# Projecting the second layer's queries transposed, rotating them there, and a new order of items

## The chip, the cores and the metric

The kernel runs on one core of a Trainium2 chip. The metric is the device time of one execution in microseconds. TensorE (PE; its weight loads are the row PEld), VectorE (DVE), ScalarE (ACT), GpSimd (POOL) and SyncE (SP, which here only issues DMAs) each work through an instruction list of their own and meet at semaphores.

## The reference, cut to what matters

Two cross-attention layers run over a batch of 16, each with 256 rows of 128 channels and a context of 64 rows. The first layer (linear attention over the context beside a windowed softmax over the row's own sequence) is not touched except that its items move in the order. The second layer is:

```python
q = (decoder_query @ Wq).reshape(B, Sq, H, Dh)        # H = 16 heads, Dh = 64
k = (encoder_key_value @ Wk).reshape(B, Skv, H, Dh)
v = (encoder_key_value @ Wv).reshape(B, Skv, H, Dh)
q = rope(q)                                           # x1, x2 = x[..., 0::2], x[..., 1::2]
k = rope(k)                                           # x1*cos - x2*sin, x2*cos + x1*sin
scores = einsum('bhqd,bhkd->bhqk', q / sqrt(Dh), k)
attn = softmax(where(mask, scores, -1e9))
y = layernorm(decoder_query + (attn @ v).reshape(B, Sq, H * Dh) @ Wo)
```

## The kernel before, in words

Each batch goes through four stages, L (load), A (projections of layer one, in three bf16 parts), B (attention of layer one, with K and P items for the keys and values of layer two) and C (layer two). The stages are software-pipelined: in step s of 19, stage L works on batch s, A on batch s-1, B on s-2, C on s-3. So steps 3 to 15 hold all four, step 16 holds A, B and C, step 17 B and C, and step 18 C alone.

Within a step the work is cut into items, and the list `ORDER` (line 88) fixes by hand in which order every engine emits its part of them; an item is `name:j`, with j one of the two tiles of 128 rows. There is no scheduler at run time: an instruction waits for its semaphore and all behind it on its engine wait too. Items that TensorE fills use a ring of 8 PSUM banks of 128x512 (`RING`, line 100) in turn; the ninth item of the ring waits until the first one's bank is drained.

The queries of layer two before: `C.q0` and `C.q1` (line 586) take one tile j of x1 as the stationary operand and 512 columns of the weights as the moving one, in three matmuls (`mm3`, lines 416 to 420: values and weights are held as an upper and a lower part). The bank holds 128 rows of x by 512 query columns. VectorE multiplies it by the cosine (line 771) and in two strided halves by the sine (line 777) into `qa` and `qb`, GpSimd adds the two (line 994), TensorE transposes the sum with four transposes (`C.t0`, `C.t1`, line 595), ScalarE copies it out of PSUM to `qT` (line 727), and `C.s0`, `C.s1` (lines 604 and 606) make the scores against the block-diagonal keys `kbd`. Then follow maximum (912), subtraction (919), exponential (731), sum and reciprocal (926, 929), the product with the reciprocal on GpSimd (999), transposes `C.p0`, `C.p1` (613, 735), and the product with the values `C.y` (621), its normalization (933 to 942, 1004, 946) and the output (1007, 1010).

Lines that the steps below also touch: `A.qk` (line 476: six matmuls with 256 columns), the window scores `B.s`, `B.d` (lines 852, 859), `L.norm` (793, 986, 796), `A.xT` (799 to 807), `A.lo` (817), `P.k0` and `P.k1`, which run in every second step with the mask products of lines 837 and 838, `K.kT` (683 to 688), which copies the rotated keys into the diagonal blocks of `kbd`, and the loads of constants `load_last` (line 331).

Of the kernel before, what the change touches and what calls it, by code (L numbers as in the profile page):

```python
# [35 lines left out]
ALU = mybir.AluOpType  # L36
# [4 lines left out]
S = 64  # L41
# [14 lines left out]
class Batch:  # L56
# [46 lines left out]
    "C.q0", "C.q1", "C.t0", "C.t1", "C.s0", "C.s1", "C.p0", "C.p1", "C.y")]  # L103
# [77 lines left out]
def build(nc, x, ctx, mask, norm_w, wq, wkv, wqf, wkf, wwin, wout, w1q, w1k, w1v, w1o, gamma, beta,  # L181
          tab_ident, tab_window, tab_blocks, tab_rope, tab_big, out, scratch):
    es = ExitStack()
    with es:
# [24 lines left out]
        cosq, sinq = sb("cosq", [128, NJ, HD1]), sb("sinq", [128, NJ, HD1])  # L209
# [47 lines left out]
        cosk, sink = sb("cosk", [128, HD1]), sb("sink", [128, HD1])  # L257
        coskm, sinkm = sb("coskm", [128, HD1]), sb("sinkm", [128, HD1])
# [7 lines left out]
        qa, qb = sb("qa", [128, 2, 512]), sb("qb", [128, 2, 512])  # L266
        qT = sb("qT", [128, 2, 4, 128])
# [31 lines left out]
        c_qr = sem("c_qr")  # L299
# [10 lines left out]
        def _(sp):  # L310
# [101 lines left out]
        def _(pe):  # L412
# [43 lines left out]
            def emit(st):  # L456
                for name, j in ORDER:
# [133 lines left out]
                    if name in ("C.t0", "C.t1"):  # L591
                        i = int(name[-1])
                        pe.wait_ge(c_qr, b.tile(2, j, i + 1))
                        for k in range(4):
                            last = tr(r[:, 128 * k:128 * k + 128], qa[:, i, 128 * k:128 * k + 128], ident[:, :])  # L595
# [491 lines left out]
```

## Time and profile before

| | |
|---|---|
| median of 3 runs | 681.38 us (681.19 to 682.7) |
| time of the profiled execution | 683.75 us |
| its span, first to last instruction | 681.9 us |
| PE busy | 601.0 us, 88%, 6077 matmuls |
| DVE busy | 598.5 us, 88%, 1560 instructions |
| ACT busy | 343.7 us, 50%, 713 instructions |
| POOL busy | 244.9 us, 36%, 283 instructions |
| granted TensorE clock | 0.996 of full speed |

The span is what the trace covers; 1.85 us lie around it. Busy times of different engines overlap. A matmul's recorded time contains a latency that overlaps with the next one, so what a matmul costs a busy TensorE is read from start to start, and the same holds for DVE, where a 128x512 instruction is recorded with 0.68 us and the next starts 0.60 us after it.

### The profile page before, as it was taken

The numbers are of one execution on the slowest core, as the hardware profiler recorded it, in microseconds if no ns is written. First come the engines' busy times: TensorE is split into PE (matmuls) and PEld (weight loads), VectorE is DVE, ScalarE is ACT, GpSimd is POOL, SyncE is SP. The second block draws the span as 40 slices with busy tenths as digits, with TensorE's granted clock in tenths as the row PEclk, the third lists the DMA queues.
The fourth block names the chain that finished last, engine by engine and source line by source line (L and its number), as shares of the span: only waits on it lengthen the run. The fifth ranks groups of instructions, "written<-read, shape, count | busy, mean of one in ns | idle before, by whom it ended". The sixth has DMA issues, their size and how long they took to land.

```text
span 681.9 us, 16717 instructions
## 1 busy us (share of the span) xinstructions
PE 601.0 (88%) x6077; PEld 501.7 (74%) x6077; DVE 598.5 (88%) x1560; ACT 343.7 (50%) x713; POOL 244.9 (36%) x283
## 2 busy tenths in 40 slices
PE   1637899999999999999999999999999999999975
PEld 0525677886878777886878777886878777887854
DVE  6428898999989998999989998999989998999873
ACT  1214554654646554654646554654646554655532
POOL 7102133334243433334242433344242433344343
PEclk9999999999999999999999999999999999999998
DMA  4181726253635326253635326253635326251010
GB/s 131 52 173 46 125 67 105 70 82 84 102 81 91 62 70 105 74 78 83 103 79 92 62 70 106 74 77 84 102 83 85 66 64 111 60 81 40 6 37 8
DMA packets 126518, 54.05 MB, mean 79 GB/s; under 512 B 83046, under 2 KB 123238, under 8 KB 125670
## 3 DMA queue, kind: packets, MB, share of 16 engines
q1 hardware_dynamic: 126438, 52.99, 39.9%
q8 instruction: 50, 0.82, 0.6%
q14 instruction: 30, 0.25, 0.1%
HBM read 28.32 MB, written 16.25 MB: 65 GB/s over the span
## 4 chain that ended last, share of the span: by engine, by line
DVE 68%; PE 13%; issue 10%; SPq 3%; ACT 2%; POOL 2%; DMA 1%; DVEq 0%; POOLq 0%; ACTq 0%
DVE mx L852 10%; DVE pw L859 9%; DVE qb L777 6%; DVE mx L912 6%; DVE qa L771 5%; DVE pex L919 5%; DVE lsum L926 4%; PE ring L621 3%; DVE lo L817 2%; DVE comb L885 2%; PE ring L551 2%; DVE xs L796 1%; PE ring L613 1%; DVE rest L813 1%; DVE rden L876 1%
## 5 line engine op out<-in xcount | busy, mean ns | idle before, releaser
L994 POOL TENSOR_TENSOR qa<-qa,qb 128x512 f32<-128x512 f32 x64 | 81.4, 1277 | 163.8 <-DVE qb L777 163.8
L999 POOL TENSOR_TENSOR pex<-pex,rsum 128x512 f32<-128x512 f32 x64 | 66.2, 1045 | 144.4 <-DVE rsum L929 144.1
L709 ACT ACTIVATE pt<-ring 128x512 f32<-128x512 f32 x128 | 74.1, 602 | 36.3 <-PE ring L544 36.3
L852 DVE TENSOR_REDUCE mx<-ring 128x4 f32<-128x512 f32 x128 | 85.1, 675 | 3.1 <-PE ring L527 2.6
L859 DVE TENSOR_TENSOR pw<-ring,mx 128x512 f32<-128x512 f32 x128 | 86.5, 676 | 1.1
L544 PE MATMUL ring<-ident,pw 128*128 128x128 f32 x512 | 75.7, 274 | 0.2 <-DVE pw L859 0.2
L621 PE MATMUL ring<-vo,pT 128*128 128x128 f32 x512 | 65.1, 281 | 7.2 <-DVE kb L777 4.0
L621 PEld LDWEIGHTS ring<-vo,pT 128*128 128x128 f32 x512 | 61.5, 195 | 10.6 <-DVE kb L777 5.3
L606 PEld LDWEIGHTS ring<-kbd,qT 128*128 128x128 f32 x512 | 67.3, 192 | 2.0
L606 PE MATMUL ring<-kbd,qT 128*128 128x128 f32 x512 | 67.4, 275 | 0.0
L544 PEld LDWEIGHTS ring<-ident,pw 128*128 128x128 f32 x512 | 57.9, 141 | 2.1 <-DVE pex L919 1.5
L727 ACT COPY qT<-ring 128x512 f32<-128x512 f32 x64 | 37.5, 587 | 43.1 <-PE ring L595 43.1
L731 ACT ACTIVATE pex<-pex 128x512 f32<-128x512 f32 x64 | 40.6, 634 | 28.7 <-DVE pex L919 28.7
L527 PEld LDWEIGHTS ring<-kst,qst 112*128 112x128 bf16 x512 | 40.2, 98 | 16.5 <-issue 0.8
L702 ACT ACTIVATE wt<-ring,ones_col 128x512 f32<-128x512 f32 x64 | 40.6, 685 | 22.6 <-PE ring L537 22.6
L527 PE MATMUL ring<-kst,qst 112*128 112x128 bf16 x512 | 50.4, 221 | 0.0
L524 PE MATMUL ring<-window,ident 128*128 128x512 bf16 x128 | 49.7, 388 | 0.0
L777 DVE TENSOR_TENSOR qb<-ring,sinq 128x256 f32<-128x256 f32 x128 | 47.6, 412 | 0.0
L735 ACT COPY pT<-ring 128x512 f32<-128x512 f32 x64 | 37.5, 587 | 17.9 <-PE ring L613 17.9
L595 PE MATMUL ring<-ident,qa 128*128 128x128 f32 x256 | 40.0, 279 | 6.3 <-POOL qa L994 5.6
L912 DVE TENSOR_REDUCE mx<-ring 128x8 f32<-128x512 f32 x64 | 43.4, 679 | 2.1 <-PE ring L606 2.1
L771 DVE TENSOR_TENSOR qa<-ring,cosq 128x512 f32<-128x512 f32 x64 | 43.5, 679 | 1.8 <-PE ring L420 1.8
(163 smaller groups left out, 1381.1 us busy)
## 6 DMA issues: line engine op xcount, KB each, us to landing
vo<-vpair SPq DMA_DIRECT2D x32, 256.0 KB, 3.5
kst<-stack SPq DMA_DIRECT2D x16, 480.0 KB, 7.0
qst<-stack SPq DMA_DIRECT2D x64, 96.0 KB, 4.2
kst<-stack SPq DMA_DIRECT2D x16, 288.0 KB, 4.8
stack<-hi SPq DMA_DIRECT2D x48, 80.0 KB, 2.1
stack<-hi SPq DMA_DIRECT2D x48, 64.0 KB, 2.0
stack<-mid SPq DMA_DIRECT2D x32, 80.0 KB, 2.1
xa<-in_x SPq DMA_DIRECT2D x16, 128.0 KB, 2.3
```

What stands on the lines that cost most here:

```text
L527: last = mm(r[:, 128 * k:128 * k + 128], qst[p][0:KS, h, j, :, :].rearrange("r e t -> r (e t)"), kst[p][0:KS, h, 128 * j:128 * j + 128], s ...
L544: last = tr(r[:, 128 * k:128 * k + 128], pw[:, 4 * g + k, :], ident[:, :])
L606: last = mm(r[:, 128 * k:128 * k + 128], qT[:, i, k, :], kbd[p][:, 4 * i + k, :], start=False, stop=k == 3)
L621: last = mm(r[:, 0:128], pT[:, k // 4, k % 4, :], vo[p][:, k, :], start=k == 0, stop=k == PAIRS - 1)
L709: nc.scalar.activation(pt[:, 4 * g:4 * g + 4, :].rearrange("r h t -> r (h t)"), r, ACT.Exp, scale=float(HD0) ** -0.5).then_inc(ring_draine ...
L771: v.tensor_tensor(out=dst_a.rearrange("t (h d) -> t h d", d=HD1), in0=src.rearrange("t (h d) -> t h d", d=HD1), in1=cos.broadcast_to([n, h ...
L777: last = v.tensor_tensor(out=d4[:, :, :, e], in0=s4[:, :, :, 1 - e], in1=c4[:, :, :, e].broadcast_to([n, heads_n, HD1 // 2]), op=ALU.mult)
L852: v.tensor_reduce(out=mx[:, 4 * g:4 * g + 4], in_=r.rearrange("t (h r) -> t h r", r=128), axis=AX.X, op=ALU.max).then_inc(b_max, 1)
L859: last = v.tensor_tensor(out=pw[:, 4 * g:4 * g + 4, :], in0=ring[:, bank, :].rearrange("t (h r) -> t h r", r=128), in1=top, op=ALU.subtract)
L912: v.tensor_reduce(out=mx1[:, 8 * i:8 * i + 8], in_=r.rearrange("t (h s) -> t h s", s=S), axis=AX.X, op=ALU.max).then_inc(c_max, 1)
L994: g.tensor_tensor(out=qa[:, i, :], in0=qa[:, i, :], in1=qb[:, i, :], op=ALU.add).then_inc(c_qr, 1)
L999: g.tensor_tensor(out=pex[:, i, :].rearrange("t (h s) -> t h s", s=S), in0=pex[:, i, :].rearrange("t (h s) -> t h s", s=S), in1=rs, op=ALU ...
```

## The change

- `C.q0` to `C.q3` replace `C.q0`, `C.q1` and `C.t0`, `C.t1`. An item now takes two blocks of 128 weight columns as the stationary operand and all 256 rows of the batch as the moving one (two times `mm3` with 256 columns), so that the bank holds two pairs of heads by 256 rows, already transposed. All four wait for both tiles of x1.
- The columns of Wq and Wk are permuted on the host, so that within a pair of heads the even dimensions fill the first 64 partitions and the odd ones the last 64.
- ScalarE copies the two halves of the bank with the partitions exchanged to `qs` (two 64x512 copies an item), GpSimd multiplies `qs` by the transposed sine, VectorE multiplies the bank by the transposed cosine into `qT` (one 128x512 instruction, after ScalarE's copies), GpSimd adds. `C.s0` waits for the sums of q0 and q1, `C.s1` for those of q2 and q3.
- `K.kT` fills `kbd` with two 128-partition activations that scale by a selector, in place of two 64-partition copies; the clearing of `kbd` at the start is gone.
- The keys' rotation works on the permuted layout, with tables of 128 columns; the tables loaded are larger (`cosT`, `sinT` 128x256, `cosk`, `sink` 128 wide, `sel`).
- `ORDER` is another list for all stages.

```diff
-    A.xT:0 C.q0:0 B.lin0:0 B.lin1:0 B.s0:0 B.s1:0 A.qk:0 B.d0:0 A.rest:0 A.enc:0 P.v0:1 B.d1:0 C.q1:0 P.v1:1
...
+    B.s0:0 A.xT:0 B.d0:0 C.q0:0 B.lin0:0 B.lin1:0 B.s1:0 B.s2:0 B.d1:0 L.load:0 C.q1:0 B.d2:0 A.qk:0 A.rest:0
+    B.t0:0 A.enc:0 B.s3:0 A.load:0 C.q2:0 A.mid:0 B.d3:0 C.q3:0 A.vw:0 A.emid:0 B.t1:0 C.s0:0 A.lo:0 C.d0:0
+    A.elo:0 B.t2:0 C.e0:0 A.w0:0 B.lpv:0 B.lin0:1 B.s0:1 A.w1:0 B.t3:0 B.s1:1 C.n0:0 B.d0:1 P.v0:1 C.s1:0
+    B.lin1:1 C.d1:0 C.e1:0 B.d1:1 B.pv:0 B.s2:1 P.v1:1 B.t0:1 C.n1:0 B.d2:1 C.p0:0 B.s3:1 C.s0:1 B.d3:1
+    B.t1:1 C.d0:1 B.t2:1 C.p1:0 P.k0:0 C.s1:1 C.d1:1 B.lo:0 C.e0:1 B.t3:1 C.n0:1 B.o:0 C.e1:1 C.n1:1
+    B.norm:0 B.lpv:1 B.pv:1 P.k1:0 A.hi:0 C.y:0 C.p0:1 B.lo:1 A.w2:0 B.cT:0 C.p1:1 B.o:1 B.norm:1 L.norm:1
+    A.rd:0 P.v2:1 P.v3:1 C.fin:0 B.op:0 C.y:1 B.cT:1 K.vo:1 K.kT:1 B.op:1 B.xT:0 B.xT:1 C.fin:1
...
-                load(2, qa[:, :, :], w1q.rearrange("c (a n) -> c a n", a=2))
-                load(2, cosq[:, :, :], tab_rope[0].rearrange("(j t) d -> t j d", t=128))
-                load(2, sinq[:, :, :], tab_rope[1].rearrange("(j t) d -> t j d", t=128))
+                load(2, qT[:, 0:4, :].rearrange("c k t -> c (k t)"), w1q)
+                load(2, cosT[:, :], tab_rope_t[0])
+                load(2, sinT[:, :], tab_rope_t[1])
+                load(2, sel[:, :], tab_sel)
...
+                        if n == 0:
+                            for k in range(NJ):
+                                drained(pe, ring_drained, st.last, "B.xT", k)
+                        xU, xL = (a[p][:, :, :].rearrange("c j t -> c (j t)") for a in (x1U, x1L))
+                        for k in range(2):
+                            cols = slice(256 * n + 128 * k, 256 * n + 128 * k + 128)
+                            last = mm3(r[:, T * k:T * k + T], w1q_r[:, 0, cols], w1q_r[:, 1, cols], xU, xL)
                         last.then_inc(ring_filled[bank], 1)
...
-                        drained(pe, ring_drained, st, f"C.t{i}", j, own=bank)
+                        pe.wait_ge(c_qr, b.at(4, 2 * i + 2))
...
-                            last = cp(kbd[p][q, :, q], r[q, :].rearrange("d (k s) -> d k s", s=S))
+                            last = nc.scalar.activation(kbd[p][:, :, S * e:S * e + S], r.rearrange("d (k s) -> d k s", s=S), ACT.Identity,
+                                                        scale=sel[:, e:e + 1])
...
+                        wait(act, c_qr, b.at(4, n + 1) - 2)
+                        for e in range(2):
+                            last = cp(qs[64 * e:64 * e + 64, n % 2, :], r[64 - 64 * e:128 - 64 * e, :])
+                        last.then_inc(c_qs, 1)
...
-                        rope(qa[:, i, :], qb[:, i, :], r, cosq[:, j:j + 1, :], sinq[:, j:j + 1, :], 128, ring_drained[bank])
+                        cos = cosT[:, :].rearrange("d (a t) -> d a t", a=1).broadcast_to([128, 2, T])
+                        v.tensor_tensor(out=qT[:, 2 * n:2 * n + 2, :], in0=r.rearrange("d (k t) -> d k t", t=T), in1=cos,
+                                        op=ALU.mult).then_inc(ring_drained[bank], 1)
...
-                        g.tensor_tensor(out=qa[:, i, :], in0=qa[:, i, :], in1=qb[:, i, :], op=ALU.add).then_inc(c_qr, 1)
+                        pool.wait_ge(c_qs, b.at(4, n + 1))
+                        g.tensor_tensor(out=part, in0=part, in1=sin, op=ALU.mult).then_inc(c_qp, 1)
                         drained(pool, ring_drained, st, name, j)
+                        pool.wait_ge(c_qp, b.at(4, n + 1))
+                        g.tensor_tensor(out=qT[:, 2 * n:2 * n + 2, :], in0=qT[:, 2 * n:2 * n + 2, :], in1=part, op=ALU.add).then_inc(c_qr, 1)
```

## Rows read from the trace of the kernel before

**Rows 1.** The page, busy time and share of the span of each engine.
```profile
PE 601.0 (88%) x6077; PEld 501.7 (74%) x6077; DVE 598.5 (88%) x1560; ACT 343.7 (50%) x713; POOL 244.9 (36%) x283
```

**Rows 2.** The page, the chain that ended last, share of the span by engine.
```profile
DVE 68%; PE 13%; issue 10%; SPq 3%; ACT 2%; POOL 2%; DMA 1%; DVEq 0%; POOLq 0%; ACTq 0%
```

**Rows 3.** Busy time by engine in two neighbouring steps: stretch, length, each engine, clock.
```profile
313.85:350.83 36.98, 34.16 (x367) 28.50 (x365) 34.03 (x93) 19.69 (x43) 12.80 (x15) 1.00 0.44 86
350.83:390.50 39.67, 38.45 (x392) 32.38 (x391) 37.93 (x102) 22.50 (x48) 15.34 (x17) 1.00 0.42 80
```

**Rows 4.** Waits of DVE in these two steps: in total, times, longest.
```profile
DVE xs L796 <- POOL rstd L986: 1.6, 2, 0.8
DVE zn L946 <- POOL rstd L1004: 0.9, 1, 0.9
DVE x L893 <- PE ring L579: 0.3, 1, 0.3
```

**Rows 5.** DVE in order of time: start, duration, line; query items that open steps.
```profile
83.85 0.68 DVE L771 TENSOR_TENSOR qa<-ring,cosq 128x512 f32<-128x512 f32 x1
...
313.85 0.68 DVE L771 TENSOR_TENSOR qa<-ring,cosq 128x512 f32<-128x512 f32 x1
314.45 0.74 DVE L777 TENSOR_TENSOR qb<-ring,sinq 128x256 f32<-128x256 f32 x2
315.11 1.27 DVE L852 TENSOR_REDUCE mx<-ring 128x4 f32<-128x512 f32 x2
...
651.96 0.69 DVE L771 TENSOR_TENSOR qa<-ring,cosq 128x512 f32<-128x512 f32 x1 [0.16 <-PE ring L420]
```

**Rows 6.** PE in order of time, one step: A.qk, C.t, C.q and what follows each.
```profile
314.25 0.37 PE L418 MATMUL ring<-xnU,wq_r 128*128 128x256 f32 x1
...
315.04 0.33 PE L490 MATMUL ring<-ctxT,wkf_s 128*128 128x64 f32 x2
...
325.77 0.61 PE L595 MATMUL ring<-ident,qa 128*128 128x128 f32 x4
326.21 0.60 PE L544 MATMUL ring<-ident,pw 128*128 128x128 f32 x4
...
327.06 0.48 PE L418 MATMUL ring<-w1q_r,x1U 128*128 128x512 f32 x1
...
327.84 1.05 PE L484 MATMUL ring<-wwin_s,xnT 128*128 128x128 f32 x8
```

**Rows 7.** Groups of instructions, shapes apart: busy, mean ns of one, idle before.
```profile
L999 POOL TENSOR_TENSOR pex<-pex,rsum 128x512 f32<-128x512 f32 x64 | 66.2, 1045 | 144.4 <-DVE rsum L929 144.1
L731 ACT ACTIVATE pex<-pex 128x512 f32<-128x512 f32 x64 | 40.6, 634 | 28.7 <-DVE pex L919 28.7
L727 ACT COPY qT<-ring 128x512 f32<-128x512 f32 x64 | 37.5, 587 | 43.1 <-PE ring L595 43.1
L687 ACT COPY kbd<-ring 64x512 f32<-64x512 f32 x32 | 18.6, 581 | 21.2 <-PE ring L516 21.1
```

**Rows 8.** One line's instructions: duration ns min/median/max, first and last start.
```profile
L994 POOL TENSOR_TENSOR qa<-qa,qb x64: 1264/1277/1288, 85.3 to 663.2; 128x512 f32<-128x512 f32 x64
L817 DVE TENSOR_TENSOR lo<-rest,mid x16: 679/1198/1200, 26.4 to 592.7; 128x512 bf16<-128x512 f32 x16
L838 DVE TENSOR_SCALAR sinkm<-sink,mcol x8: 249/1080/1083, 73.2 to 608.1; 128x64 f32<-128x64 f32 x8
```

**Rows 9.** All engines in order of time: a POOL instruction with a DVE instruction inside.
```profile
325.36 1.05 POOL L999 TENSOR_TENSOR pex<-pex,rsum 128x512 f32<-128x512 f32 x1 [2.68 <-DVE rsum L929]
...
325.75 1.20 DVE L817 TENSOR_TENSOR lo<-rest,mid 128x512 bf16<-128x512 f32 x1
```

**Rows 10.** DVE waiting in step 1 for the last loads; the page's GB/s by slices.
```profile
49.47 0.69 DVE L745 CAST w1k_r<-qb 128x1024 fp32r<-128x1024 f32 x1 [11.29 <-DMA beta_s<-in_L_xattn_ln_beta]
```
```profile
GB/s 131 52 173 46 125 67 105 70 82 84 102 81 91 62 70 105 74 78 83 103 79 92 62 70 106 74 77 84 102 83 85 66 64 111 60 81 40 6 37 8
```

**Rows 11.** PE in the last step: its first query item and its last product.
```profile
650.98 0.47 PE L418 MATMUL ring<-w1q_r,x1U 128*128 128x512 f32 x1
...
673.29 3.42 PE L621 MATMUL ring<-vo,pT 128*128 128x128 f32 x16 [0.77 <-ACT pT L735]
```

More of the change, by code:

```diff
@@ L583, in emit @@
                         tr(r[:, 0:128], x1[p][:, j, :], ident[:, :]).then_inc(ring_filled[bank], 1)
-                    if name in ("C.q0", "C.q1"):
-                        i = int(name[-1])
-                        drained(pe, ring_drained, st.last, "B.xT", j, own=bank)
-                        cols = slice(512 * i, 512 * i + 512)
-                        mm3(r, x1U[p][:, j, :], x1L[p][:, j, :], w1q_r[:, 0, cols], w1q_r[:, 1, cols]).then_inc(ring_filled[bank], 1)
[L591 to L595, printed above, removed]
+                    if name in ("C.q0", "C.q1", "C.q2", "C.q3"):
+                        n = int(name[-1])
+                        if n == 0:
[5 more added lines that the diff above has]
+                            last = mm3(r[:, T * k:T * k + T], w1q_r[:, 0, cols], w1q_r[:, 1, cols], xU, xL)
                         last.then_inc(ring_filled[bank], 1)
@@ L765, in _, with rope @@
             last.then_inc(consts, 1)
-            dve.wait_ge(cleared, 17)
-            def rope(dst_a, dst_b, src, cos, sin, n, done):
-                heads_n = src.shape[-1] // HD1
-                v.tensor_tensor(out=dst_a.rearrange("t (h d) -> t h d", d=HD1), in0=src.rearrange("t (h d) -> t h d", d=HD1),
-                                in1=cos.broadcast_to([n, heads_n, HD1]), op=ALU.mult)
-                s4 = src.rearrange("t (h i two) -> t h i two", two=2, i=HD1 // 2)
-                d4 = dst_b.rearrange("t (h i two) -> t h i two", two=2, i=HD1 // 2)
-                c4 = sin.rearrange("t a (i two) -> t a i two", two=2)
-                for e in range(2):
-                    last = v.tensor_tensor(out=d4[:, :, :, e], in0=s4[:, :, :, 1 - e],
-                                           in1=c4[:, :, :, e].broadcast_to([n, heads_n, HD1 // 2]), op=ALU.mult)
+            dve.wait_ge(cleared, 15)
+            def rope(dst_a, dst_b, src, cos, sin, done):
+                pairs = lambda a: a.rearrange("s (k d) -> s k d", d=2 * HD1)
+                v.tensor_tensor(out=pairs(dst_a), in0=pairs(src), in1=cos.broadcast_to([128, 4, 2 * HD1]), op=ALU.mult)
+                for o in range(2):
+                    this, other = slice(HD1 * o, HD1 * o + HD1), slice(HD1 * (1 - o), HD1 * (1 - o) + HD1)
+                    last = v.tensor_tensor(out=pairs(dst_b)[:, :, this], in0=pairs(src)[:, :, other],
+                                           in1=sin[:, :, this].broadcast_to([128, 4, HD1]), op=ALU.mult)
                 last.then_inc(done, 1)
@@ L974, in _ @@
                     n += 1
+            pool.wait_ge(cleared, n)
             pool.wait_ge(consts, 1)
```

75 lines of the change are left out of this document (36 added, 39 removed).

## The prediction

> **What bounds the kernel now.** I read the page's busy shares first, and they do not decide: PE and DVE are both busy 88% of the span [rows 1]. The chain that ended last decides: 68% of it runs through DVE and 13% through PE [rows 2]. Next I cut out two neighbouring steps, from the first query item of one to that of the next but one. They last 36.98 and 39.67 us (the second has the keys' rotation P.k), 76.65 together, 38.3 a step, and DVE is busy for 34.03 + 37.93 = 71.96 of them [rows 3]. It waits by name only 1.6 us for the reciprocal root in L.norm, 0.9 for the one in C.fin, and 0.3 for PE [rows 4]; the remaining 1.9 us are short gaps. So DVE goes from one instruction to the next nearly all the time. PE's records give 72.61 busy in the same stretch, but with latencies that overlap. Adding up PE's items start to start (their kinds and counts in the step, by spacings like those of [rows 6]) I get 34.9 us a step, against 38.3. PE is the second engine, by some 3 us a step, and ACT (42.2 in two steps) and POOL (28.1) are far off [rows 3].
>
> The first step with queries opens at 83.85, the last, step 18, at 651.96 [rows 5]: 15 steps in 568.1 us, 37.9 each. What the change does per step counts 15 times; the start and the last step are added by themselves.
>
> **DVE.** Before, a query item costs from 313.85 to 315.11 = 1.26 us: 0.60 for the cosine product, 0.66 for the two halves of the sine product [rows 5]. After, the cosine product alone stays, 128x512 out of PSUM with a table from SBUF as before. Four items a step either way. Removed: 4 x 0.66 = **2.64 us a step**. The keys' rotation keeps three instructions of the same sizes: nothing. The mask products of lines 837 and 838 get 128 columns for 64, in every second step: under 0.2 us, left out.
>
> **PE.** An item of 3 matmuls with 512 columns costs 327.06 to 327.84 = 0.78 us; four transposes cost 325.77 to 326.21 = 0.44 [rows 6]. Four of each are 4.88 us a step. The new item has six matmuls with 256 columns and a weight load each, which is just what A.qk has: 314.25 to 315.04 = 0.79 [rows 6]. Four are 3.16. Removed: 1.72 us, and PE comes down to 33.2. As DVE comes down to about 35.7 (38.3 - 2.64) with its waits, PE stays second, and its saving shows only as slack.
>
> **ACT.** Four copies of 587 ns go, eight of 64x512 come, at the 581 ns of line 687 [rows 7]: +2.3 us on an engine at 21.1 of 38.3. Covered, as long as nothing behind waits: the copies are queued among the exponentials of B.t and C.e, and the cosine product on DVE and both GpSimd instructions wait for them. K.kT has two activations on 128 partitions for two copies on 64; the trace has 128x512 activations at 634 ns [rows 7], so 0.1 us more, hidden.
>
> **POOL.** Each item gets a product beside the sum. The sum takes 1277 ns [rows 8]; a product with a broadcast operand 1045 [rows 7]. The sine has a full row for each column, so I take 1277, nearest in shape: +5.1 us a step, from 14.1 to 19.2, half the step. POOL has the room.
>
> But a busy POOL holds up DVE. `lo` (line 817) takes 679 ns at its shortest and 1198 at the median, `sinkm` (line 838) 249 and 1080 [rows 8]. Both are SBUF to SBUF, and in the timeline the long `lo` starts at 325.75 inside a GpSimd product that ends at 326.41 and finishes 0.54 us after that end [rows 9]: it stood still until POOL was through. POOL's own sum keeps to 1264 to 1288 [rows 8]. Now `lo` loses 0.52 us a step and `sinkm` 0.83 in every second, some 0.95 a step. If hits grow with POOL's busy time, 14.1 to 19.2, it is 1.3: **+0.4 us a step**. The bounds: none hit (-0.95), or two instructions more, each behind a whole GpSimd one (+2.6). In the new order A.lo stands right behind C.q3 and C.s0, when POOL works off q2 and q3, and that keeps me above zero.
>
> The Trainium skill (SBUF — State Buffer, Who interferes with whom) says that a DVE instruction with two SBUF inputs, or in a two-port mode, and a GpSimd instruction block each other fully, whichever came first going on. By that rule the PSUM-reading instructions, most of DVE's, are immune and only `lo`, `xs`, `xn`, the mask products and the like are exposed. The trace agrees for `lo` and `sinkm`.
>
> **The order and the new waits.** C.q0 needs both tiles of x1, the last results of the step before; s0:0, A.xT and d0 stand between on DVE (some 3 us), more than PE's 0.79 and ACT's 1.2. I walked the new list by hand with the durations above, from the start of C.q0 on PE: q1 is full at 3.0, copied at 4.2, its sum at 7.0; PE comes to C.s0:0 at 8.1. q3 is full at 6.7, its sum is out at 12.3; C.s1:0 comes at 12.6. So no stall, but little to spare, and DVE may stand some tenths at C.q3 for the copies. The wait of 0.9 us in C.fin may go, because C.fin now has B.op between, the one in L.norm stays. Between -0.9 and +2 a step for all this; I take 0, as the two small ones cancel.
>
> Sum a step: -2.64 + 0.40 + 0 = -2.24, times 15 = **-33.6 us**.
>
> **Start.** DVE waits 11.29 us for the last constants in step 1 [rows 10]. Ahead of them stand 192 KB more: 128 for the sine and cosine tables, 64 for those of the keys. At the 173 GB/s of that slice [rows 10] this is 1.1 us; one more issue, fewer short rows. Between 0 and 2, I take **+1**. The cleared `kbd` costs nothing now, because the first loads come later.
>
> **Last step.** C runs alone, and its latency counts. Before: the first query matmul at 650.98, the last product over at 676.7, 25.7 us [rows 11]. After: fill 0.8, copies 1.2 and then GpSimd in a row, 2 x 1.28 an item: sums at 4.7, 7.3, 9.9 and 12.4. C.s1:0 until 13.8; maximum, subtraction, exponential, sum with 0.6 to 0.7 each and the reciprocal until 17.2; GpSimd's product (1.04) 18.3; p1:0, then C.s1:1 until 20.2; the same chain again until 24.7; transposes and copy 26.1, and the last product with its 3.4 us: 29.6. **+4** (0 to 6).
>
> **Total**: -33.6 + 4 + 1 = -28.6. The span of the profiled execution, 681.9, becomes 653.3 (its own time 683.75 becomes 655.1); it lies 0.5 above the median of the runs, and 681.38 - 28.6 = **652.8 us**. The forecast's own range is 644 to 661.
>
> **Rivals.**
> 1. The new order also hides waits. If DVE's named waits, 1.4 a step, go and the collisions do not grow, a step saves 4.04: 681.4 - 60.6 + 5 = 626. PE with 33.2 a step would stand just below, at 34.3. Half of the way from the forecast gives 639, which is the price I take. For: nearly nothing but DVE's list bounds it. Against: the wait in L.norm stands as it was, and PE at 34.9 of 38.3 and DVE at 36 of 38.3 a step are seldom free of each other.
> 2. The collisions grow to their upper part, or the copies come late: a step saves 1.0, and -15 + 5 gives 671. For: [rows 9] shows the mechanism, POOL gets 36% more work. By the skill's rule of the exclusive lock (SBUF — State Buffer, Who interferes with whom) it is a question of which instruction of either engine starts first. Against: few DVE instructions are exposed.
> 3. Slower: the scores wait for the rotated queries. Their path is now PE, ACT, POOL, POOL, with POOL in strict order, and C.s0 needs two items of it, where before it needed one. If C.s0 and C.s1 each stall PE for one GpSimd instruction and DVE has nothing else in its list, 2.56 a step is lost: (2.56 - 2.24) x 15 + 5 = +9.8, 691. It decides from 1.9 us of stall a step on. Against: my walk finds 1.1 and 0.3 us to spare; for: so little that any late DVE item eats it.
> 4. No change: a stall of 1.8 to 2.0 a step, a narrow window.
>
> **How the numbers follow.** The forecast has 0.56, rival 1 0.15, rival 2 0.15, rival 3 0.11, no change 0.03. Faster by over 0.2% (about what a measurement of this kernel can tell from no change) is the first three: 0.86; slower 0.11. The range goes from 637, where rival 1 is priced, to 672, where rival 2 is: outside lie part of rival 1 and all of rival 3, some 0.2.
>
> **What would show it.** Right: a step of about 36 us between first query items; line 777's query group gone; the new PE items 0.79 us start to start; new GpSimd products near 1.28 us; `lo` at 1.2 us or more. Wrong: PE or DVE idle before C.s (POOL named as releaser) means rival 3; DVE idle before C.q3's product by ACT, or many stretched SBUF instructions, rival 2; a step under 35 us, rival 1. The least certain term is that of the waits, as only a walk stands behind it.

## The result, and the profile after

The changed kernel takes 660.57 us, median of 4 runs (658.5 to 662.95), beside 682.04 (681.19 to 683.25) for the kernel before, measured together with it: the ratio is 0.9685 [0.9642, 0.9728]. The forecast was 652.8 with a range of 637 to 672. The profiled execution took 658.5 us with a span of 656.7, against a forecast of 655.1 and 653.3.

First the page of the changed kernel: the busy row, the chain's shares by engine, TensorE's clock by slices, and three groups of the query items (columns as in [rows 7]).

```profile
PE 552.0 (84%) x5951; PEld 486.2 (74%) x6013; DVE 566.1 (86%) x1432; ACT 378.4 (58%) x777; POOL 327.5 (50%) x345
...
DVE 57%; PE 23%; issue 9%; POOL 5%; SPq 3%; DMA 1%; ACT 1%; DVEq 0%; POOLq 0%; ACTq 0%
...
L998 POOL TENSOR_TENSOR qs<-qs,sinT 128x512 f32<-128x512 f32 x64 | 82.0, 1281 | 21.7 <-ACT qs L729 21.7
...
L1001 POOL TENSOR_TENSOR qT<-qT,qs 128x512 f32<-128x512 f32 x64 | 85.2, 1332 | 9.2
...
L729 ACT COPY qs<-ring 64x512 f32<-64x512 f32 x128 | 74.4, 581 | 46.8 <-PE ring L421 41.0
```

Against [rows 1] and [rows 2]: VectorE is down by 32.4 us of busy time, ScalarE up by 34.7 and GpSimd by 82.6. The chain has moved, from 68% on VectorE and 13% on TensorE to 57% and 23%. The new product takes 1281 ns (1277 had been taken), the copies 581. The sum has a mean of 1332 ns, though, where line 994 took 1277 [rows 8]: something stretches some of the sums.

The same two kinds of step as in [rows 3], from one A.xT on VectorE to the next but one; below them VectorE's waits in the two, as in [rows 4], and in the last line TensorE's before the scores.

```profile
301.10:336.20 35.10, 31.38 (x363) 28.11 (x366) 32.59 (x85) 22.31 (x46) 18.14 (x20) 1.00 0.49 91
336.20:373.40 37.20, 35.49 (x381) 31.11 (x384) 35.40 (x94) 24.15 (x50) 20.70 (x22) 1.00 0.50 85
```
```profile
DVE xs L796 <- POOL rstd L988: 1.6, 2, 0.8
...
DVE mx L914 <- PE ring L606: 0.3, 1, 0.3
PE ring L604 <- POOL qT L1001: 2.0, 2, 1.4
```

A step pair is 72.3 us where it was 76.65. GpSimd comes to 19.4 us a step, forecast 19.2. The wait of L.norm is what it was and the one of C.fin is gone, as the prediction's walk had it. The scores do wait, though: C.s1:0 on TensorE stands 1.4 us in one step and 0.6 in the other for GpSimd's last sum, where the walk had 0.3 to spare.

Where the 25.2 us between the two spans (681.9 and 656.7) lie is read from the starts of A.xT, which opens each step on VectorE. First the kernel before, then the changed one: step 3, step 4 and step 16.

```profile
82.46 0.47 DVE L799 TENSOR_SCALAR xnT<-ring,nw_s 128x256 f32<-128x256 f32 x1
...
119.46 0.47 DVE L799 TENSOR_SCALAR xnT<-ring,nw_s 128x256 f32<-128x256 f32 x1
...
579.43 0.47 DVE L799 TENSOR_SCALAR xnT<-ring,nw_s 128x256 f32<-128x256 f32 x1
```
```profile
83.81 0.47 DVE L799 TENSOR_SCALAR xnT<-ring,nw_s 128x256 f32<-128x256 f32 x1
...
119.28 0.48 DVE L799 TENSOR_SCALAR xnT<-ring,nw_s 128x256 f32<-128x256 f32 x1
...
552.91 0.48 DVE L799 TENSOR_SCALAR xnT<-ring,nw_s 128x256 f32<-128x256 f32 x1
```

- Up to step 3: +1.35.
- Steps 3 to 15, thirteen of them: 496.97 became 469.10, -27.9, or **-2.14 a step** (-2.21 once the steps repeat).
- Step 16, up to the first query matmul of step 17 (617.53 before, 589.28 after): 38.1 became 36.4, -1.7.
- Step 17, B and C alone, from first query matmul to first query matmul (650.98 and 622.18): 33.45 became 32.90, -0.55.
- Step 18, from there to the end: 30.92 became 34.52, +3.6.

The sum is -25.2. TensorE in order of time in steps 17 and 18 of the changed kernel:

```profile
591.59 0.36 PE L419 MATMUL ring<-x1U,w1q_r 128*128 128x256 f32 x1
...
592.39 0.60 PE L545 MATMUL ring<-ident,pw 128*128 128x128 f32 x4
...
597.02 0.38 PE L604 MATMUL ring<-mrow,ones 128*128 128x512 bf16 x1 [1.60 <-POOL qT L1001]
...
602.31 0.38 PE L604 MATMUL ring<-mrow,ones 128*128 128x512 bf16 x1 [1.23 <-POOL qT L1001]
...
622.18 0.36 PE L419 MATMUL ring<-x1U,w1q_r 128*128 128x256 f32 x1 [0.80 <-DVE x1L L900]
...
629.88 0.59 PE L604 MATMUL ring<-mrow,ones 128*128 128x512 bf16 x1 [4.71 <-POOL qT L1001]
...
635.14 0.59 PE L604 MATMUL ring<-mrow,ones 128*128 128x512 bf16 x1 [2.97 <-POOL qT L1001]
...
649.46 2.02 PE L621 MATMUL ring<-vo,pT 128*128 128x128 f32 x16 [0.77 <-ACT pT L738]
```

A new query item runs from 591.59 to 592.39, 0.80 us start to start (0.79 had been taken). In step 17, which has no A work, TensorE waits for GpSimd's sums before C.s0:0 and C.s1:0, and in step 18 for longer. The last product is over at 651.48, 29.3 us after the first query matmul; the prediction worked out 29.6, and [rows 11] gave 25.7 before. The two agree less well than they look. The sixteen matmuls of the last product took 3.42 us before and 2.02 here; up to its start it is 22.3 us before and 27.3 now, 5.0 more, where the prediction had 26.1.

**The collisions.** One line's instructions of the changed kernel, as in [rows 8], and below them all engines in order of time, as in [rows 9]:

```profile
L817 DVE TENSOR_TENSOR lo<-rest,mid x16: 683/1659/1743, 26.1 to 562.7; 128x512 bf16<-128x512 f32 x16
...
L829 DVE TENSOR_TENSOR lo<-erest,mid x16: 225/683/702, 27.0 to 564.9; 128x64 bf16<-128x64 f32 x16
...
L838 DVE TENSOR_SCALAR sinkm<-sink,mcol x8: 279/284/285, 72.8 to 574.6; 128x128 f32<-128x128 f32 x8
...
L1001 POOL TENSOR_TENSOR qT<-qT,qs x64: 1262/1278/1549, 87.3 to 633.7; 128x512 f32<-128x512 f32 x64
```
```profile
310.77 1.28 POOL L998 TENSOR_TENSOR qs<-qs,sinT 128x512 f32<-128x512 f32 x1
310.91 1.68 DVE L817 TENSOR_TENSOR lo<-rest,mid 128x512 bf16<-128x512 f32 x1
312.19 1.53 POOL L1001 TENSOR_TENSOR qT<-qT,qs 128x512 f32<-128x512 f32 x1
...
313.12 0.68 DVE L829 TENSOR_TENSOR lo<-erest,mid 128x64 bf16<-128x64 f32 x1
...
313.86 0.38 PE L604 MATMUL ring<-mrow,ones 128*128 128x512 bf16 x1 [1.37 <-POOL qT L1001]
```

`lo` starts inside the product, which ends at 312.05, and ends 0.54 us after that; the sum that GpSimd starts at 312.19 is then stretched to 1.53 us, and the small `lo` of line 829 (0.21 us in the kernel before) starts inside it and takes 0.68. C.s1:0 on TensorE (313.86) waits 1.37 us for that stretched sum; C.s0:0 had started at 308.44 without a wait. Over their shortest times a step now loses 0.98 us in line 817 and 0.47 in line 829; before, it lost 0.52 in line 817 and 0.83 in every second step in line 838, which now keeps to 0.28 with twice the columns. `coskm`, line 837, had a median of 466 ns over a shortest of 246, and now 280. In VectorE's records a step loses 0.98 + 0.47 = 1.45 where it lost 0.52 + (0.83 + 0.22) / 2 = 1.05: the +0.40 of the prediction, in part by other instructions than it named. What this is worth in the step is another question, which the next section takes up.

### The profile page after: what moved, and what is told of

It is laid out like the page before. It is cut to its first block, busy times and chain, and to the rows that moved or that the text cites. A ratio compares the mean times of both kernels' runs of the same rounds, so it can differ in the third digit from the quotient of the medians.

```text
span 656.7 us, 16574 instructions
## 1 busy us (share of the span) xinstructions
PE 552.0 (84%) x5951; PEld 486.2 (74%) x6013; DVE 566.1 (86%) x1432; ACT 378.4 (58%) x777; POOL 327.5 (50%) x345
## 4 chain that ended last, share of the span: by engine, by line
DVE 57%; PE 23%; issue 9%; POOL 5%; SPq 3%; DMA 1%; ACT 1%; DVEq 0%; POOLq 0%; ACTq 0%
DVE mx L852 8%; DVE pw L859 8%; DVE pex L921 4%; DVE mx L914 4%; PE ring L621 4%; DVE qT L908 3%; DVE lo L817 3%; DVE lsum L928 3%; PE ring L606 3%; PE ring L613 3%; PE ring L545 3%; DVE xs L796 2%; PE ring L552 2%; POOL qT L1001 2%; POOL qs L998 2%
## 5 line engine op out<-in xcount | busy, mean ns | idle before, releaser
L729 ACT COPY qs<-ring 64x512 f32<-64x512 f32 x128 | 74.4, 581 | 46.8 <-PE ring L421 41.0
L998 POOL TENSOR_TENSOR qs<-qs,sinT 128x512 f32<-128x512 f32 x64 | 82.0, 1281 | 21.7 <-ACT qs L729 21.7
L1001 POOL TENSOR_TENSOR qT<-qT,qs 128x512 f32<-128x512 f32 x64 | 85.2, 1332 | 9.2
L606 PEld LDWEIGHTS ring<-kbd,qT 128*128 128x128 f32 x512 | 69.3, 197 | 2.2
L606 PE MATMUL ring<-kbd,qT 128*128 128x128 f32 x512 | 69.4, 280 | 0.0
L738 ACT COPY pT<-ring 128x512 f32<-128x512 f32 x64 | 37.8, 590 | 34.9 <-PE ring L613 34.7
L702 ACT ACTIVATE wt<-ring,ones_col 128x512 f32<-128x512 f32 x64 | 42.7, 693 | 20.2 <-PE ring L538 19.8
L908 DVE TENSOR_TENSOR qT<-ring,cosT 128x512 f32<-128x512 f32 x64 | 43.9, 685 | 8.7 <-ACT qs L729 8.7
L992 POOL TENSOR_TENSOR ka<-ka,kb 128x512 f32<-128x512 f32 x16 | 20.6, 1288 | 57.2 <-DVE kb L777 57.2
L613 PE MATMUL ring<-ident,pex 128*128 128x128 f32 x256 | 39.7, 278 | 10.4 <-DVE pw L859 6.2
```

Of the source, the lines that this page charges most:

```text
L606: last = mm(r[:, 128 * k:128 * k + 128], qT[:, 4 * i + k, 128 * j:128 * j + 128], kbd[p][:, 4 * i + k, :], start=False, stop=k == 3)
L729: last = cp(qs[64 * e:64 * e + 64, n % 2, :], r[64 - 64 * e:128 - 64 * e, :])
L998: g.tensor_tensor(out=part, in0=part, in1=sin, op=ALU.mult).then_inc(c_qp, 1)
L1001: g.tensor_tensor(out=qT[:, 2 * n:2 * n + 2, :], in0=qT[:, 2 * n:2 * n + 2, :], in1=part, op=ALU.add).then_inc(c_qr, 1)
```

## Experiments

All ratios are to the kernel before, measured beside each; its median was 682.8 to 683.2 here. "Steps" are the intervals from one A.xT to the next once they repeat, short and long: 36.98 and 39.67 before, 35.05 and 37.18 after. In the first runs theory A is the prediction's account, by which VectorE's work sets the pace and the list is neutral; the others give TensorE, the list or GpSimd a share. One execution of each kernel was profiled.

**The changed kernel once more.**

> The changed kernel again, unaltered, for its spread: its four runs lie between 658.5 and 662.95 us where those of the kernel before lie between 681.2 and 683.3. Theory A (the steady steps are paced by VectorE and repeat exactly): 658 to 663 again, and the profiled execution has the same 35.06 and 37.2 us between the steps' A.xT; a slower execution loses its time before step 3 or in the last step, at the low TensorE clock. Theory B (the steps themselves vary, because what GpSimd and VectorE block of each other depends on timing): the steps of this execution differ from those by some tenths.

Measured: 663.78 us (663.48 to 663.95), 0.9725 [0.9705, 0.9745]. From step 7 on its steps agree with those of the first execution within 0.04 us, as theory A has it, yet the time is 3.2 us longer. The stretches around the start of the profiled executions, first of the changed kernel in its first run, then in this one (columns as [rows 3]; the last but two is the granted clock):

```profile
40.00:60.00 20.00, 6.03 (x41) 4.72 (x43) 8.83 (x14) 1.44 (x3) 5.07 (x2) 0.50 0.63 128
...
83.80:119.30 35.50, 31.77 (x365) 28.51 (x369) 32.83 (x86) 22.32 (x46) 17.66 (x18) 1.00 0.46 76
```
```profile
40.00:60.00 20.00, 6.67 (x44) 4.99 (x45) 9.09 (x14) 1.69 (x3) 5.07 (x2) 1.00 0.63 127
...
85.30:122.60 37.30, 34.27 (x369) 30.12 (x370) 32.89 (x85) 22.29 (x46) 17.76 (x18) 0.94 0.44 69
...
652.95 3.50 PE L621 MATMUL ring<-vo,pT 128*128 128x128 f32 x16 [0.77 <-ACT pT L738]
```

Step 4 begins at 119.28 in one and 122.55 in the other; from there to the first query matmul of step 18 they take 502.9 and 503.1 us, and at the end the second is 1.5 longer, because its last product takes 3.50 us for 2.02. So the two executions differ in the start and the end, where their granted clocks differ, and hardly between. Steps that repeat can be compared to a few hundredths; whole times only to some 3 us.

**`lo` out of GpSimd's way.**

```diff
-    ... B.t1:0 C.s0:0 A.lo:0 C.d0:0 A.elo:0 B.t2:0 ... B.lin1:1 C.d1:0 C.e1:0
+    ... B.t1:0 C.s0:0 C.d0:0 B.t2:0 ... B.lin1:1 C.d1:0 A.lo:0 A.elo:0 C.e1:0
```

> The changed kernel with A.lo and A.elo moved in the list from beside C.s0:0, where GpSimd works off the rotation of q2 and q3, to behind C.d1:0, where it has nothing. Theory A (VectorE sets the pace, and lines 817 and 829 stand in the trace at 1.66 and 0.68 us because GpSimd blocks them; alone they take 0.68 and 0.21): 1.45 us less a step, times 14, -20: about 640 us. Theory B (VectorE and TensorE share the pace, TensorE with some 33.2 us a step): half of it comes, about 650. Theory C (the stretched instructions lie in slack, as VectorE is not the bound any more): 660, no change.

Measured: 655.9 us (655.24 to 658.1), 0.9609 [0.9588, 0.9629]; steps 34.40 and 36.52, -0.65 each against the changed kernel, nearest to theory B's half. The line of `lo`, and the two steps by windows:

```profile
L817 DVE TENSOR_TENSOR lo<-rest,mid x16: 680/681/692, 25.9 to 566.2; 128x512 bf16<-128x512 f32 x16
...
303.90:338.30 34.40, 31.75 (x366) 28.07 (x365) 31.36 (x86) 22.41 (x46) 17.85 (x19) 1.00 0.56 93
338.30:374.80 36.50, 35.58 (x384) 31.03 (x384) 34.17 (x93) 24.32 (x50) 20.38 (x22) 1.00 0.53 87
```

Both instructions are back at their shortest time (0.68 and 0.22), so VectorE has 1.45 us less to do in a step, but the step gives 0.65. The collision is thus shown as a cost, with less than half of its length. The chain of the second window, of the same kernel, names what takes over: GpSimd's eight instructions in a row, and TensorE's C.s1:0 behind them.

```profile
339.92 1.31 POOL qs L998
...
349.33 1.29 POOL qT L1001
350.75 0.38 PE ring L604
```

In the changed kernel the chain of the same kind of step has 0.7 us of GpSimd; here it has over 10. That this is what stops the gain at 0.65 is read from the chain alone: no run has `lo` late and GpSimd's share reduced in all steps.

**The change without its list; its list without the change.** Two kernels cross the two halves: the changed kernel with the old order (`C.t` items left out, `C.q2` and `C.q3` where `C.q0:1` and `C.t1:0` stood), and the kernel before with the new order (its `C.t` and second-tile items put where the like of them stand).

```diff
-    B.s0:0 A.xT:0 B.d0:0 C.q0:0 B.lin0:0 B.lin1:0 B.s1:0 ...
+    A.xT:0 C.q0:0 B.lin0:0 B.lin1:0 B.s0:0 B.s1:0 A.qk:0 ...
```

> The changed kernel with the list of before: C.q0:0 and C.q1:0 at their old places, C.q2:0 at that of C.q0:1, C.q3:0 at that of C.t1:0, the other five query items left out. Theory A (the gain is the work taken off VectorE, 2.64 us a step, in whatever order): 655 to 668 us. Theory B (the path PE, ScalarE, GpSimd, GpSimd is too long for that list: C.s0:0 stands three items behind C.q0 and would wait for the sum of q1, out some 7 us after C.q0, for 2 to 3 us a step): about 695 us, and C.s0 waits for GpSimd's sum in the trace.

Measured: 787.81 us (785.63 to 789.72), 1.1542 [1.1511, 1.1572]; steps from 42.1 to 47.4, 44.3 on average. This is far beyond what either theory gave. VectorE's waits in two steps, 351.1 to 439.5:

```profile
DVE qT L908 <- ACT qs L729: 9.2, 5, 3.4
```

and TensorE's in the same window:

```profile
PE ring L604 <- POOL qT L1001: 7.9, 4, 3.5
```

VectorE stands at the cosine product for ScalarE's copies, and the scores stand on TensorE for GpSimd's sums. The second is the mechanism of rival 3, the first the late copies that rival 2 names; with both the steps are 6 us longer than in the kernel before. A small part may be the clock: with these waits it was granted at 0.96 in both steps, where it was 1.00 in the kernel before.

> The kernel before with the new list: C.q0:0, C.q1:0 at their places, C.t0:0 and C.q0:1 at that of C.q2:0, C.t1:0 at that of C.q3:0, C.t0:1 behind B.lpv:0, C.q1:1 behind B.s1:1, C.t1:1 behind B.s2:1. It does all the work of before on VectorE. Theory A (the list by itself brings little, the wait of 0.9 us in C.fin in every second step at most): 675 to 690 us. Theory B (the list brings much of the gain): 670 or less.

Measured: 700.01 us (698.98 to 700.19), 1.0253 [1.0231, 1.0275]; steps 37.43 and 40.78, 0.78 more on average. The new list is slower with the old projection, which neither theory had. TensorE waits in two steps of it:

```profile
PE ring L595 <- POOL qa L994: 3.4, 2, 1.7
```

These are the transposes of the rotated queries, for which TensorE waits 0.6 us in the two steps of [rows 3]. The collisions are gone in this kernel: lines 817, 829 and 838 have medians of 0.68, 0.22 and 0.25 us. So VectorE has 1.05 us a step less to do, and the step is longer all the same. Neither half gives a gain: the list costs 0.8 a step alone, the projection 6 alone, and together they save 2.14. The list's value is that it gives the new, longer path of the queries (copies, product, sum) the time that it needs.

**VectorE's share alone, in the kernel before.** Line 777's four pairs a step are left out for the queries, which are then not rotated rightly.

```diff
-                        rope(qa[:, i, :], qb[:, i, :], r, cosq[:, j:j + 1, :], sinq[:, j:j + 1, :], 128, ring_drained[bank])
+                        v.tensor_tensor(out=qa[:, i, :].rearrange("t (h d) -> t h d", d=HD1), in0=r.rearrange("t (h d) -> t h d", d=HD1),
+                                        in1=cosq[:, j:j + 1, :].broadcast_to([128, 8, HD1]), op=ALU.mult).then_inc(ring_drained[bank], 1)
```

> The kernel before without the queries' sine products on VectorE (line 777 for C.q; qb keeps what it holds, GpSimd still adds it, so the queries are not rotated rightly). It takes off VectorE just what the change takes off, 4 x 0.66 = 2.64 us a step, and nothing from TensorE. Theory A (VectorE is the bound of the kernel before, by some 3 us a step): -2.64 x 15 = -40, 642 us. Theory B (TensorE with 34.9 us a step comes close behind and has waits of its own): a third to a half is lost, 655 to 660. Theory C (not VectorE's busy time but its waits set the end): under 10 us gained, above 671.

Measured: 669.73 us (669.51 to 669.98), 0.9808 [0.9792, 0.9824]; steps 35.61 and 39.30. Of the 2.64 us that VectorE no longer does, the short step gives 1.37 and the long one 0.37, 0.87 on average. The time lies between theories B and C. The chains of a long step (start, us, what) show why. First the only piece of the kernel before, from 349.5 to 389.1, that is not VectorE's or a short gap; then this kernel, from 342.1 to 381.4:

```profile
385.30 0.72 POOL rstd L986
```
```profile
341.99 0.43 PE ring L418
...
361.40 0.91 PE ring L606 x8
...
362.33 0.69 DVE mx L913
...
381.22 0.29 DVE x1L L900
```

With VectorE's share gone, the first 20 us run on TensorE with next to no gap, and the rest on VectorE. All four query items lie in those 20 us (their products start from 343.5 to 359.5). In the short step before it TensorE leads for 28 of 35.6 us. In the kernel before, VectorE led the whole long step and 25.5 of the 37 us of the short one, so its list was full, as [rows 4] showed; yet TensorE was so close behind it that taking work from VectorE there makes TensorE the limit at once.

**TensorE's share alone, and both.** One transpose of four in each C.t, 12 fewer a step, or 1.3 us at the 0.44 for four of [rows 6] (then with the sine product left out as well). The scores are then made from queries that are in part stale.

```diff
-                        for k in range(4):
+                        for k in range(1):
                             last = tr(r[:, 128 * k:128 * k + 128], qa[:, i, 128 * k:128 * k + 128], ident[:, :])
```

> The kernel before with one transpose of four in C.t0 and C.t1 (three quarters of the transposed queries are stale, the scores are made from them all the same). Off TensorE: 3 x 0.11 x 4 = 1.3 us a step, as the whole change takes 1.72; nothing off VectorE. Theory A (TensorE has slack): within 2 us of before, 681. Theory B (TensorE shares the pace): 1.3 x 15 x a half, 672.

> The kernel before without the queries' sine products and with one transpose of four: both of the last two edits at once (the queries are neither rotated rightly nor complete). Alone the first gained 13 us (in the trace 1.37 us in a short step, 0.38 in a long one, where its other engine has more work) and the second nothing. Theory A (VectorE and TensorE bind together, the long steps above all, where TensorE has the value and key products of P; only taking work off both helps): the long step falls by 1.3 more, to 38.0, the short one by some tenths: 655 to 660 us. Theory B (what keeps the rest is waiting in the list of before, not TensorE's work): 668 to 670, as without the sine products alone.

Measured: with one transpose 683.2 us (682.75 to 685.88, 10 runs), 1.0016 [1.0003, 1.0029], steps 36.98 and 39.67, to the hundredth those of before. With both 663.21 (662.84 to 663.8), 0.9708 [0.9688, 0.9728], steps 35.22 and 39.01, -1.2 on average. Less TensorE work alone is worth nothing (theory A); with VectorE's share gone it adds 0.34 a step (0.39 in the short, 0.29 in the long), less than theory A of that run had and more than B. In the old list both savings together reach, by the step, a little over half of what the change gets in the new one. That the new order spreads what is left would explain it, but no run shows this by itself. In the whole time the two kernels are even (663.21 beside 660.57 and 663.78): this one reaches step 3 at 80.6 us, the changed kernel at 83.8 and 85.3, and from the last A.xT to the end it takes 99.7 us, the changed kernel 103.8 and 105.3.

**GpSimd's product left out of the changed kernel.** The queries are then not rotated rightly.

```diff
-                        g.tensor_tensor(out=part, in0=part, in1=sin, op=ALU.mult).then_inc(c_qp, 1)
...
-                        pool.wait_ge(c_qp, b.at(4, n + 1))
```

> The changed kernel without GpSimd's product with the sine (the queries are not rotated rightly; ScalarE copies and GpSimd adds as before). GpSimd has 5.1 us less a step, and a query is ready 1.28 us sooner per item. Theory A (GpSimd's new work costs in two places: it stretches VectorE's lines 817 and 829, about 1 us a step, and it lengthens the last step, where four items stand behind each other, by 4 x 1.28): -14 - 5 = -19, about 641 us. Theory B (GpSimd's work is wholly hidden in the steps, and counts in the last one alone): 655. Theory C (hidden everywhere): 660.

Measured: 648.28 us (646.8 to 652.06), 0.9501 [0.947, 0.9532]; steps 34.43 and 36.52, -0.65 each. So GpSimd's four new products, 5.1 us a step, cost 0.65 of it and are otherwise hidden; the time lies between theories A and B. From the last A.xT to the end this kernel takes 97.9 us (103.8 and 105.3 in the two executions of the changed kernel): some 6 us of the last steps are GpSimd's products. The large `lo` has not gone back to its short time, the small one has:

```profile
L817 DVE TENSOR_TENSOR lo<-rest,mid x16: 681/1489/1494, 25.9 to 558.8; 128x512 bf16<-128x512 f32 x16
...
L829 DVE TENSOR_TENSOR lo<-erest,mid x16: 207/209/225, 27.3 to 560.8; 128x64 bf16<-128x64 f32 x16
```

The large `lo` meets a sum instead of a product: in both kernels one GpSimd instruction holds it, for nearly as long. VectorE is spared 1.66 - 1.49 = 0.17 us there and 0.68 - 0.21 = 0.47 in line 829, 0.64 in all, which is what the step gives. The chain of a long step is VectorE's in both kernels. This fits VectorE's time counting in full in the new list as long as VectorE leads; in a_lo_late it stopped counting at 0.65 of 1.45.

**TensorE's share in the changed kernel.** Two of the three matmuls of each product in C.q are kept, so the queries are less exact: 1.0 us a step less by [rows 6].

```diff
-                            last = mm3(r[:, T * k:T * k + T], w1q_r[:, 0, cols], w1q_r[:, 1, cols], xU, xL)
+                            o = r[:, T * k:T * k + T]
+                            mm(o, w1q_r[:, 0, cols].bitcast(F32R), xU.bitcast(F32R), start=True, stop=False)
+                            last = mm(o, w1q_r[:, 1, cols].bitcast(F32R), xU.bitcast(F32R), start=False, stop=True)
```

> The changed kernel with two of the three matmuls of each query product (the part of x1L is left out, the queries are less exact). Off TensorE: 8 x 0.12 = 1.0 us a step, nothing off the others. Theory A (TensorE still has slack behind VectorE): within 2 us of the changed kernel, 659 to 661. Theory B (TensorE has become the bound or shares it): 1.0 x 15 and the half of it at least, 645 to 653.

> The changed kernel with A.lo and A.elo moved behind C.d1:0 and two matmuls of three in the query products (the part of x1L is left out, so the queries are less exact). Moving the two gained 0.65 us of VectorE's 1.45 a step, leaving out the matmul alone 0.22 of TensorE's 1.0. Theory A (the two engines bind together): both at once give more than the sum, 1.45 us a step against the changed kernel, 34.6 on the average: about 644 us. Theory B (independent): 0.87 a step, 652.

Measured: 659.92 us (659.69 to 660.88), 0.9666 [0.9652, 0.968], steps 34.83 and 36.95, -0.22 each; and with `lo` moved as well (a_lo_two) 651.16 us (650.2 to 652.44), 0.9532 [0.9511, 0.9553], steps 34.18 and 36.29, again -0.22 against a_lo_late, as theory B of that run has it. A fifth of what TensorE is spared comes off the step, whether or not VectorE is relieved, so TensorE alone bounds neither kernel. Where that fifth lies in the step was not looked for.

**The last step.** `lo` late, and in step 18, where no B work stands beside it, VectorE does the sine product.

```diff
+                        if st.b is None:
+                            part = qs[:, n % 2, :].rearrange("d (k t) -> d k t", t=T)
+                            sin = sinT[:, :].rearrange("d (a t) -> d a t", a=1).broadcast_to([128, 2, T])
+                            v.tensor_tensor(out=part, in0=part, in1=sin, op=ALU.mult).then_inc(c_qp, 1)
...
-                        g.tensor_tensor(out=part, in0=part, in1=sin, op=ALU.mult).then_inc(c_qp, 1)
+                        if st.b is not None:
+                            g.tensor_tensor(out=part, in0=part, in1=sin, op=ALU.mult).then_inc(c_qp, 1)
```

> The changed kernel with A.lo and A.elo moved as before and, in step 18 alone, the sine product on VectorE, which is idle there, in place of GpSimd. Theory A (in the last step GpSimd's eight instructions in a row hold up the scores: C.s0:0 waits 4.7 us and C.s1:0 3.0 for their sums, and leaving all sine products out took 6 us off the stretch from the last A.xT to the end): 3 to 5 us less than the 655.9 of the kernel that moves A.lo alone, 651 to 653. Theory B (the rest of the chain follows at its own pace and TensorE's low clock takes it back): 655 to 656.

Measured: 652.6 us (650.84 to 656.03), 0.9562 [0.9536, 0.9588]. TensorE in step 18 of this kernel:

```profile
616.57 0.36 PE L419 MATMUL ring<-x1U,w1q_r 128*128 128x256 f32 x1 [0.80 <-DVE x1L L900]
...
623.12 0.58 PE L604 MATMUL ring<-mrow,ones 128*128 128x512 bf16 x1 [3.59 <-POOL qT L1006]
...
627.46 0.59 PE L604 MATMUL ring<-mrow,ones 128*128 128x512 bf16 x1 [2.04 <-POOL qT L1006]
...
641.78 2.02 PE L621 MATMUL ring<-vo,pT 128*128 128x128 f32 x16 [0.77 <-ACT pT L738]
```

The waits are 3.59 and 2.04 for 4.71 and 2.97, and the last product is over 27.2 us after the first query matmul, for 29.3, with a last product of 2.02 us in both: 2.1 of the 5.0 us come back that the last step had lost ahead of that product. The time is where theory A has it.

**The loads.** On top of that, the two weights are loaded ahead of the tables, with a semaphore of their own.

```diff
+                load(2, qs[:, :, :], w1k.rearrange("c (a n) -> c a n", a=2))
+                load(2, qT[:, 0:4, :].rearrange("c k t -> c (k t)"), w1q)
+                for p in range(2):
+                    load(3, cosk[S * p:S * p + S, :], tab_rope[0])
...
```

> As the kernel before it in this call (A.lo and A.elo moved, the last step's sine product on VectorE), and the two weight matrices loaded first with a semaphore of their own, so that VectorE's conversion in step 1 does not wait for the tables, gamma and beta. Theory A (the start lost 2 us against the kernel before because VectorE waits 17.5 us for beta_s): 2 to 3 us less than that kernel, 649 to 650. Theory B (the stack's DMA in front of B.s0 and the low TensorE clock set the start): no difference above 1 us.

Measured: 651.33 us (650.54 to 652.52), 0.9533 [0.9512, 0.9554]. VectorE's first use of the weights, in the changed kernel and in this one:

```profile
51.17 0.69 DVE L748 CAST w1k_r<-qs 128x1024 fp32r<-128x1024 f32 x1 [17.51 <-DMA beta_s<-in_L_xattn_ln_beta]
```
```profile
49.32 0.69 DVE L748 CAST w1k_r<-qs 128x1024 fp32r<-128x1024 f32 x1 [12.86 <-DMA qT<-in_L_xattn_Wq]
```

It comes 1.85 us sooner than there, and 1.57 sooner than in the kernel without this edit (50.89). Step 3 begins 1.2 us sooner than in that kernel (84.35 for 85.56), but step 4 at 122.0 for 122.1: step 3 took 37.6 us at a granted clock of 0.91, for 36.5 at 0.95. So nothing is left of it in these two executions, and how much of that is the clock stays open. The 1.3 us between the medians lie inside the spread of either.

This is the fastest version that does the whole work: some 9 us under the changed kernel's first median, 12 under its second.

Not tried: VectorE's cosine product without its wait for ScalarE's copies.

## Why the prediction was right, and where it missed

**What came out as forecast.** The sum per step was -2.24 and -2.14 was measured. The parts of it that have a row (measured in brackets): the removed pairs (line 777's query group is gone), the new PE item 0.79 (0.80), the GpSimd product 1277 ns (1281), GpSimd 19.2 us a step (19.4), the collisions' +0.40 in VectorE's records (1.45 - 1.05), C.s0:0 on TensorE 8.1 us after C.q0 (7.9), L.norm's wait staying and C.fin's going. The exclusive lock that the Trainium skill describes (SBUF — State Buffer, Who interferes with whom) is borne out in both directions: `lo` (1.66 us for 0.68) and the small `lo` of line 829 (0.68 for 0.21) stand still while a GpSimd instruction runs, and the sum is stretched (1.53 for 1.28) when `lo` goes first.

**The step that failed: what VectorE's work is worth, and that the list is neutral.** The prediction took VectorE's 2.64 us a step at full value because its list had next to no gaps, wrote TensorE's 1.72 off as slack, and put 0 for the list, as "the two small ones cancel". The runs show: 2.64 us less on VectorE are worth 0.87 in the old list, 1.3 us less on TensorE nothing alone and 0.34 beside it, the new list alone costs 0.8 although it frees VectorE of 1.05 us of collisions, the new projection alone costs 6, and only the two together give 2.14. In the new list VectorE's time seems to count in full for 0.65 us (a_no_sine), but no further when 1.45 are taken off (a_lo_late), so the +0.40 for collisions is no price in the step either. The effects were large and of both signs and came out near the sum by their interplay, not by the addition that the prediction made: that -2.24 was met by -2.14 is in good part luck. What hid it was the mean over a step: VectorE busy for 36 of 38.3 us and TensorE's items adding to 34.9 look like one bound and a second with 3 us of room, but once VectorE's share was gone TensorE led 20 us of the long step and 28 of the short one.

**Two terms near by luck.** The start was +1 and +1.35 was measured, but the repeated execution has +2.8 at step 3, and the earlier loads of a_loads left no gain at step 4: that the larger tables cost this microsecond is not shown. The last step was +4 and +3.6 was measured. The chain up to the last product had grown by 5.0 us where the forecast had 3.8, and that product took 1.4 us less than before; in the repeated execution, with 3.50 for it, the last step is 5.1 longer than before.

**Rival 3** was weighed right in kind: the scores do wait for the rotated queries where the list gives them too little time (a_old_list, 788 us, far above the 691 priced), and in steps 17 and 18 in the changed kernel itself. In the steps with all work the walk held for C.s0:0 and missed for C.s1:0: q3's sum came 13.2 us after C.q0, not 12.3, and TensorE stood for it 1.4 and 0.6 us. The chains of both steps have no part of this wait in them. **Rival 2** had the mechanism (moving the two instructions out of the way gives 0.65 a step), and most of its size was already in the forecast. **Rival 1** didn't come.

**The miss of 7.8 us** in the median has three parts. (1) Counting: 15 steps at full value. Thirteen saved 2.14 each, but step 16 saved 1.7 and step 17 only 0.55, where without A work GpSimd's sums come late (the waits of 1.60 and 1.23). That is 2.2 us; the thirteen other steps add 1.3, the start (+1.35 for +1) 0.35, and the last step gives back 0.4: together the 3.4 between 653.3 and 656.7. (2) The prediction took its sum from a median of 681.38, 2.4 under the profiled execution's 683.75; the 0.5 that it names between them sets the median against the span of 681.9, not against the time. (3) The changed kernel's profiled execution is the fastest of its four, 2.1 under their median. The last two are how the executions scatter: the repeated profile differs by 5.0 us from the first one, nearly all of it before step 4 and in step 18. Why an execution gets the lower clock at its start stays open.

## What to carry to other kernels

Where two engines are both busy for nine tenths of a step, don't price a saving on the fuller engine at its whole length, even where its list has no gaps and the chain of waits runs on it. Here the chain of the long step ran on VectorE from end to end, and 2.64 us less gave 0.37 there. What counts is how soon the next engine leads; leaving the work out in a trial kernel and reading the chain of that one shows it. A change that gives a path more links (here copies, product, sum for one sum) has to be timed together with its list; here either half alone was the slower kernel, by 2.5% and by 15%. Count the first and last steps of a pipeline apart, for there a longer path is laid bare: steps 16 to 18 here changed by -1.7, -0.55 and +3.6 us, where the steps before them gave -2.14 each.

## What the runs showed of the hardware that was not expected

- The standstill works both ways within one pair: a 128x512 `lo` of 0.68 us takes 1.66 when it starts inside a GpSimd product, and the GpSimd sum behind it then takes 1.53 for 1.28. A 128x64 instruction of 0.21 us takes 0.68.
- It mattered little which GpSimd instruction held `lo`: it took 1.66 us beside a product and 1.49 beside a sum, with the product left out.
- Two executions of one program differ by 5 us of 660, with the steps from 7 on the same within 0.04 us. From 40 to 60 us the granted clock was 0.50 in one and 1.00 in the other, from step 3 to step 4 it was 1.00 and 0.94, and their last products took 2.02 and 3.50 us: the one with the lower clock at the very start was the faster in all. It is no rule: a_lo_late also had 0.50 from 40 to 60 us, and began step 4 at 123.7 us, later than either.
